# Two attention layers in one kernel: the first layer's residual copy and loads a row sooner, both low parts between two maxima

### What is the reference?

```python
C_Z, H_Z, W_Z, NH, C = (128, 256, 256, 4, 64)
x = (pair_rep - mu) * jax.lax.rsqrt(var + EPS) * ln_w + ln_b      # ln_w, ln_b: (C_Z, H_Z, W_Z)
q, k, v = proj(wq), proj(wk), proj(wv)                            # 'oc,bcij->boij', 4 heads of 64
g = jax.nn.sigmoid(proj(wg_w) + wg_b.reshape(1, NH, C, 1, 1))
bias = jnp.einsum('hc,bcij->bhij', wb, x)
scores = jnp.einsum('bhcij,bhcik->bhijk', q, k) * scale + bias[:, :, None, :, :]
a = jax.nn.softmax(scores, axis=-1)
o = g * jnp.einsum('bhijk,bhcik->bhcij', a, v)
return jnp.einsum('oc,bcij->boij', wrep_w, o) + wrep_b.reshape(1, C_Z, 1, 1)
```

### What was edited?

Three edits. SyncE issues the loads of a pair in the odd row before, one row sooner than in the even row; the loop peels two blocks at its end for this. GpSimd makes the residual copy of pair p at the end of the turn of pair p, ahead of the normalisation of the next, and not in the turn after; one of the three products of the normalisation moves from the first part (`center_pair`) to the second (`split_pair`). VectorE takes the low queries ahead of the maximum of head 3 and not behind it.

```diff
-                if cur and k % 2 == 0 and not (isinstance(b, int) and b * 2 + k // 2 + 2 >= NP):
-                    load_pair(b * 2 + k // 2 + 2, k // 2)
+                if nxt and k % 2 == 1 and not (isinstance(b, int) and b * 2 + k // 2 + 3 >= NP):
+                    load_pair(b * 2 + k // 2 + 3, (k // 2 + 1) % 2)
                 if cur:
                     store_sums(r, k % 2)
...
-            each_row(sp, H, 4, row0)
+            each_row(sp, H, 4, row0, tail=2)
...
                 nc.gpsimd.tensor_tensor(xln[:, par], xln[:, par], rstd, ALU.mult).then_inc(S0["nstep"], 1)
+
+            def split_pair(i, par):
+                p = i * 2 + par
                 pool.wait_ge(S0["nstep"], p * 5 + 2)
                 nc.gpsimd.tensor_tensor(xln[:, par], xln[:, par], w_in[:, par], ALU.mult).then_inc(S0["nstep"], 1)
-
-            def split_pair(i, par):
-                p = i * 2 + par
                 pool.wait_ge(S0["nstep"], p * 5 + 3)
...
-            def pair0(i, par, out, rest, split, sums, center):
+            def pair0(i, par, out, first, sums, center):
                 p = i * 2 + par
                 if out:
                     normalise_outputs(p * 2 - 4)
-                if rest:
-                    residual_pair(i - 1 + par, 1 - par)
-                if split:
+                if first:
                     split_pair(i, par)
                 if sums:
                     square_pair(i - 2 + (par + 1) // 2, (par + 1) % 2)
...
                 if sums:
                     sum_pair(i - 2 + (par + 1) // 2, (par + 1) % 2)
+                if first:
+                    residual_pair(i, par)
                 if center:
                     center_pair(i + par, 1 - par)
...
                 if nxt:
                     low_part(qk_sb[:, par, 3], qk_sb[:, par, 2], psJ0[1], 1.0, S0["kh"], S0["ke"], r + 2)
+                    low_part(qk_sb[:, par, 1], qk_sb[:, par, 0], psJ0[0], -SCALE0, S0["qh"], S0["qe"], r + 2)
                 if cur:
                     bias_and_max(S0, r, 3, NH0, k % 2, nbias0, psS0[3])
-                if nxt:
-                    low_part(qk_sb[:, par, 1], qk_sb[:, par, 0], psJ0[0], -SCALE0, S0["qh"], S0["qe"], r + 2)
                 if prv:
                     gate_outputs0(r - 1, par)
```

More of the change, by code:

```diff
@@ L42, in wait, with each_row @@
     eng.wait_ge(sem, value)
-def each_row(eng, rows, blk, row):
+def each_row(eng, rows, blk, row, tail=1):
     n = rows // blk
@@ L51, in each_row @@
         row(0, k, k > 0, True, True)
-    with eng.Fori(1, n - 1) as b:
+    with eng.Fori(1, n - tail) as b:
         for k in range(blk):
             row(b, k, True, True, True)
-    for k in range(blk):
-        row(n - 1, k, True, True, k < blk - 1)
+    for b in range(n - tail, n):
+        for k in range(blk):
+            row(b, k, True, True, b < n - 1 or k < blk - 1)
     row(n, 0, True, False, False)
@@ L503, in _ @@
             center_pair(0, 0)
[L504 to L507, removed]
+            pair0(0, 0, False, True, False, True)
+            pair0(0, 1, False, True, False, True)
+            pair0(1, 0, True, True, False, True)
+            pair0(1, 1, True, True, True, True)
             with pool.Fori(2, NP // 2 - 1) as i:
                 for par in range(2):
[L510 to L514, removed]
+                    pair0(i, par, True, True, True, True)
+            pair0(NP // 2 - 1, 0, True, True, True, True)
+            pair0(NP // 2 - 1, 1, True, True, True, False)
+            pair0(NP // 2, 0, True, False, True, False)
+            pair0(NP // 2, 1, True, False, True, False)
             square_pair(NP // 2 - 1, 1)
```

### What does the profiler show before the change?

One profiled execution on the slowest core, in us unless ns is written; L12 is line 12 of the kernel. 1 busy time (PEld: TensorE's weight loads), 2 busy tenths in 40 slices (PEclk: granted clock), 3 DMA queues, 4 the chain that ended last, 5 costly groups with the idle time before them and its releaser, 6 DMA issues.

```text
span 4598.6 us, 139623 instructions
## 1 busy us (share of the span) xinstructions
PE 4219.2 (92%) x39172; PEld 3146.2 (68%) x39172; DVE 3911.1 (85%) x12527; ACT 3611.7 (79%) x11400; POOL 2478.3 (54%) x2207
## 2 busy tenths in 40 slices
PE   4547999999999999999999979999999999999999
PEld 0005666666666666666666668888888888888887
DVE  7777888888888888888888868888888888888888
ACT  3436888888888888888888868888888888888887
POOL 3006777777777777777777733333333333333333
PEclk8778999999999999999999989999999999999999
DMA  8885666666666666666666634444444444444343
GB/s 332 330 314 162 208 209 207 210 206 208 203 212 204 210 209 209 208 207 208 207 209 206 200 93 106 107 105 106 106 106 105 106 107 104 106 106 108 103 106 93
DMA packets 780178, 787.33 MB, mean 171 GB/s; under 512 B 108272, under 2 KB 607344, under 8 KB 780144
## 3 DMA queue, kind: packets, MB, share of 16 engines
q1 hardware_dynamic: 780144, 786.93, 55.4%
HBM read 443.75 MB, written 208.67 MB: 142 GB/s over the span
## 4 chain that ended last, share of the span: by engine, by line
PE 46%; issue 17%; POOL 13%; DVE 13%; DMA 4%; SPq 2%; ACT 2%; DVEq 1%; POOLq 1%; ACTq 0%
PE ps L759 11%; PE ps L661 10%; PE ps L677 5%; PE ps L621 5%; PE ps L807 4%; DVE ps L1049 4%; PE ps L795 4%; DVE qk_sb L1109 3%; POOL og_sb L476 3%; POOL sum L468 3%; POOL xln L442 3%; PE ps L736 3%; POOL xln L440 3%; POOL sum L470 3%; DVE prod L1067 2%
## 5 line engine op out<-in xcount | busy, mean ns | idle before, releaser
L1049 DVE CUSTOM_DVE_ANT_0 ps<-ps,nbias 128x256 f32<-128x256 f32 x4096 | 1638.7, 447 | 369.6 <-PE ps L621 219.5
L847 ACT ACTIVATE p_sb<-ps,nmax 128x256 f32<-128x256 f32 x2048 | 960.4, 480 | 244.4 <-DVE nmax L1049 236.2
L858 ACT ACTIVATE p_sb<-ps,nmax 128x256 f32<-128x256 f32 x2048 | 946.3, 471 | 184.8 <-DVE nmax L1049 184.7
L1067 DVE STREAM_TRANSPOSE prod<-p_sb 128x256 f32<-128x256 f32 x1024 | 601.7, 627 | 18.0 <-ACT p_sb L858 0.6
L661 PE MATMUL ps<-ident_sb,p_sb 128*128 128x128 f32 x4096 | 615.0, 273 | 0.0
L1049 DVE DVE_READ_ACCUMULATOR2_ANT nmax<- 128x1 f32 x4096 | 578.3, 141 | 0.0
L1109 DVE SCALAR_TENSOR_TENSOR qk_sb<-ps,qk_sb 128x512 f16<-128x512 f32 x768 | 530.3, 690 | 15.1 <-ACT qk_sb L890 9.8
L610 PE MATMUL ps<-qk_sb 64*128 64x256 f16 x6144 | 425.9, 271 | 96.1 <-ACT p_sb L858 94.8
L526 POOL TENSOR_TENSOR ya<-ya,mean_r 128x512 f32<-128x512 f32 x128 | 164.1, 1282 | 646.5 <-DMA ya<-x_dram 640.8
L651 PE MATMUL ps<-pT_sb,v_sb 128*64 128x256 f32 x4096 | 498.5, 385 | 1.9 <-DVE x L1143 1.1
L661 PEld LDWEIGHTS ps<-ident_sb,p_sb 128*128 128x128 f32 x4096 | 479.8, 141 | 12.3 <-ACT p_sb L847 0.4
(11 more groups left out here) (144 smaller groups left out, 9469.3 us busy)
## 6 DMA issues: line engine op xcount, KB each, us to landing
turned_dram<-prod SPq DMA_DIRECT2D x512, 256.0 KB, 2.8
pT_sb<-turned_dram SPq DMA_DIRECT2D x512, 256.0 KB, 3.2
stacked<-qk_sb SPq DMA_DIRECT2D x2048, 64.0 KB, 2.0
prod<-sums_dram SPq DMA_DIRECT2D x512, 128.0 KB, 3.0
x_in<-in_x_dram SPq DMA_DIRECT2D x128, 256.0 KB, 3.0
w_in<-in_ln_w_dram SPq DMA_DIRECT2D x128, 256.0 KB, 3.6
b_in<-in_ln_b_dram SPq DMA_DIRECT2D x128, 256.0 KB, 4.1
x_dram<-x SPq DMA_DIRECT2D x128, 256.0 KB, 2.3
```

Source lines behind the costliest of these rows:

```text
L847: nc.scalar.activation(p_sb[:, h % 4, t, :], psS[h % 2][:, t, :], ACT.Exp, bias=nmax[:, par, 2 * h + t:2 * h + t + 1], scale=-1.0, accum_o ...
L858: nc.scalar.activation(p_sb[:, h, t, :], psS0[h][:, t, :], ACT.Exp, bias=nmax[:, par, 2 * h + t:2 * h + t + 1], scale=-1.0, accum_out=rsum ...
L1049: last = v.tensor_tensor_reduce(bank[:, t, :], bank[:, t, :], nbias[:, h, t, :], 1.0, BIG, ALU.add, ALU.min, nmax[:, par, 2 * h + t:2 * h ...
L1067: last = v.transpose(blocks[:, h, :, t, :].rearrange("p (i u) j -> p i u j", u=JT), p_sb[:, h, t, :].rearrange("p (u j i) -> p i u j", u=J ...
```

### How long did it take before?

| what | value |
|---|---|
| time, median of 3 runs | 4611.23 us (4610.62 to 4616.47) |
| profiled execution, its own time | 4600.57 us |
| its span | 4598.6 us |
| TensorE (PE) busy in the span | 4219.2 us (92%) |
| VectorE (DVE) | 3911.1 us (85%) |
| ScalarE (ACT) | 3611.7 us (79%) |
| GpSimd (POOL) | 2478.3 us (54%) |
| granted TensorE clock, mean | 0.978 |

### What happened to the run time?

The kernel now needs 0.54% more time.

The kernel became slower: 4630.94 us median (4618.75 to 4642.21, 13 runs) against 4605.68 us before (4589.38 to 4619.77, 13 runs, the three of the table ahead among them), a ratio of 1.0054, 95% interval 1.0043 to 1.0065. The forecast was 4512 us. The profiled execution took 4622.98 us, with a span of 4620.8 us.

A forecast was written before the change was run, and what follows sets the result against it. The prediction took TensorE to bound the first layer, with 0.55 us of gaps a row, 141 us over 256 rows. It counted two thirds, about 0.38 us a row or 98 us, as gain: 4512 us, range 4455 to 4575.

The forecast's parts named there:

- TensorE bounds the layer, and its gaps (0.55 us a row) can be taken out.: First layer: TensorE busy 281.27 of 300 us; removing all gaps would give 141 us, two thirds were counted, 98 us.
- the larger term of the forecast: TensorE's 12.6 us wait in 300 ahead of the scores: low queries end some 0.7 us sooner, scores follow values at once.
- Without the wait for the loads GpSimd reaches the odd row's outputs earlier, and most of TensorE's 6.0 us goes.: Output projection: GpSimd's 38.2 us load wait in 17 pairs goes, and most of TensorE's 6.0 us in 300 with it.
- The pair's loads now stand before the sums in the odd row's queue, too.: Odd row's DMA queue: loads now precede the softmax sums; named as counting against the gain, with no size given.
- Head 3's maximum comes later, and ScalarE's idle time takes that up.: Head 3's maximum comes 0.68 us later, delaying exponentials and ScalarE's values copy; ScalarE's idle time takes up most of it.
- The strongest way to a slower kernel: Low queries hold VectorE until ScalarE makes the high ones: 0.15 us a row, 38 us, 4650 us; slower given 0.07.

### Why was the prediction wrong?

The forecast was 4512 us, 98 us less than before (from the 4611.23 us of the first three runs that is 4513; the 1 us plays no part). The change made the kernel 0.54% slower (4605.68 to 4630.94 us).

The gain did not come. TensorE's gaps did not set the row time; a chain through GpSimd, the output projection and VectorE did. In it the change took away GpSimd's wait for the loads, and a wait for the softmax sums came in its place, which go to memory and back through the one DMA queue behind the same 768 KB of loads. The sums reach GpSimd 7.66 us after their issue, GpSimd idles 3.57 us for them, and TensorE's wait ahead of the output projection grew from 6.0 to 19.2 us in 300. With the loads cut to a sixteenth of their bytes and the rest of the change kept, the kernel took 0.9727 of the time before.

The main cause of the loss is the move of the loads to the odd row, where the store of a finished pair goes out, too. With the loads put back into the even row and the rest of the change kept the kernel took 1.0015 of the time before, with the pair's store moved out of the loads' row instead 1.0023, with both in one row, the whole change, 1.0054. With the loads and the residual copy moved alone it took 1.0042, with the low queries moved alone 1.0008.

- *TensorE bounds the layer, and its gaps (0.55 us a row) can be taken out.* This step failed, and with it the larger term of the forecast, the 12.6 us in 300 ahead of the scores. The gap was read rightly: the profile puts it down to ScalarE, but the low queries on VectorE set it, and with them a place sooner it vanished. It brought nothing: with the low queries moved alone the kernel took 4585.8 us beside 4581.47, and of the 14.0 us in 300 in which TensorE then idled, 11.5 stood ahead of the output projection. The chain followed back in the trace of the kernel before fits that (start us, us, what):

```profile
1511.54 1.15 PE ps L736 x4
...
1516.40 0.13 DVE nmax L1049
1516.53 0.55 DVE qk_sb L1109
1517.08 0.61 DVE gr_sb L1075
...
1517.90 0.04 POOL og_sb L476
```

From the output projection (L736) it goes, by VectorE's other work, to head 3's maximum (nmax), the low queries (qk_sb) and the gates (gr_sb), and on to GpSimd's outputs (og_sb). Of TensorE only the output projection lies on this stretch, and in either order the maximum and the low queries both stand ahead of the gates. A gap is worth its length only if the chain that closes the loop gets shorter. With small loads TensorE did bound the rows: it was busy for 296.76 of 300 us.

- *Without the wait for the loads GpSimd reaches the odd row's outputs earlier, and most of TensorE's 6.0 us goes.* This step failed as well; the wait grew to 19.2 us. GpSimd's wait for loads did go (38.2 us in 300 before, none after), and GpSimd came early. But it needs two things for the outputs, its own time and the sums, and only the first was made sooner. In the kernel before, the even row's sums stood behind the loads as well:

```profile
1502.12 0.38 SPq L315 DMA_DIRECT2D b_in<-in_ln_b_dram  x1
...
1502.70 0.58 SPq L324 DMA_DIRECT2D sums_dram<-rturned  x1
...
1506.27 1.27 POOL L440 TENSOR_TENSOR xln<-x_in,mean_r 128x512 f32<-128x512 f32 x1 [2.39 <-DMA b_in<-in_ln_b_dram]
...
1510.21 1.27 POOL L476 TENSOR_TENSOR og_sb<-gr_sb,prod 128x512 f32<-128x512 f32 x1
```

GpSimd used them 7.51 us after their issue and did not idle for them, because it was late itself, from waiting 2.39 us for those loads. Taking the first wait away uncovered the second.

- *"The pair's loads now stand before the sums in the odd row's queue, too."* The cost was named and left without a price. It is the largest term: cutting the bytes of the loads took the kernel from 1.0054 to 0.9727 of the time before, some 150 us of 4600. The cut takes DMA traffic from everything, so this is an upper bound for the sums alone; and the kernel before has the same bytes, so it is what the loads cost where they stand and not what their move cost. The move cost the difference of 1.0054 and 1.0015, some 18 us. The odd row also holds the pair's store; with that store in the even row the ratio was 1.0023, so by the ratios sharing the row accounts for over half of the loss. How it does so stays open: in the rows read, the sums took 7.50 us to GpSimd with the store moved and 7.66 with the whole change, and 0.16 us in each of 128 pairs would be 20 us, enough for that difference by this estimate; but one row of each does not show it.
- *Head 3's maximum comes later, and ScalarE's idle time takes that up.* Right: ScalarE's wait for the maxima rose from 24.4 to 41.3 us in 300, and the same wait (44.5 us) stands in the kernel with small loads, the fastest of all.
- *The strongest way to a slower kernel was the low queries holding VectorE.* The sign came true by another way; the low queries alone cost nothing measurable.

The queue shows plainly in the distance from the store of the sums to the issue of their read back: 3.72 us with the loads ahead, 2.03 us with small loads ahead, 2.05 us with the loads behind both. In the last two SyncE issues the read back as soon as its other issues are done, so the loads' bytes held up the sums by 1.7 us at least. The Trainium skill, "DMA: Bandwidth & Descriptors", section "Two DMAs through the same engine are not ordered", says that within one queue of one DMA engine descriptors start in order, though they are pipelined. If so, a small transfer starts only behind those ahead of it; the trace agrees, with those 1.7 us for 16 KB of sums behind 768 KB of loads.

No place tried for the loads in the odd row was free: ahead of the sums the output projection waits (1.0054), between the store of the sums and their read back too (1.0078), and behind both the values wait for the turned probabilities (20.6 us in 300, ratio 1.0106). In smaller pieces spread over both rows they weren't tried, nor on a queue of their own. Nor is it settled whether the loads back in the even row (1.0015) differ from the low queries alone (1.0008): the intervals overlap, so a small cost of GpSimd's new order stays open.

### What carries over to other kernels?

Before moving a bulk transfer, list the small round trips that share its queue in the row it goes to, and price each by its issue and use in the trace; a transfer that is early for its own reader can be late for everybody else's. A wait that the profile shows may hide another one behind it: ask what else the waiting instruction needs, and when that arrives. Bounds are quickly had by cutting the bytes and keeping the program.

### What did the runs show of the hardware?

The row time fell with the bytes of the loads although the DMA engines' mean busy share was only 0.65 in the stretch: with the loads cut to a sixteenth the share fell to 0.57, and the layer's 255 row steps took 2123.0 us (385.1 to 2508.1), beside 2256.2 us (383.4 to 2639.6) with full loads, the same order ahead of the sums, and only the pair's store elsewhere; the two were timed together. A mean share well below 1 did not mean that a burst in the queue was harmless.
